# Windowed attention in pairs of windows: how the input is loaded and turned, the order of two steps on VectorE, and twelve matmuls without a reader

## The chip, the cores and the metric

The kernel runs on one core of a Trainium2 chip. The core has TensorE (PE, whose weight loads the profile shows as PEld), VectorE (DVE), ScalarE (ACT), GpSimd (POOL), SyncE (SP, which issues DMAs here) and 16 DMA engines. The metric is the device time of one execution in microseconds (us); lower is better. TensorE's clock has two levels, 1.2 and 2.4 GHz; the profile gives the granted clock as a share of the upper one, so 0.50 and 1.00.

## The reference

Sixteen images of 32x32 pixels and 128 channels, in fp32, go through two layers. The change touches the first half of the first layer alone, shifted window attention with a normalised residual:

```python
shifted = jnp.roll(x, (-SS, -SS), axis=(1, 2))
win = shifted.reshape(B, H_ // WS, WS, W_ // WS, WS, C).transpose(0, 1, 3, 2, 4, 5).reshape(-1, N, C)
qkv = (win @ qkv_w.T + qkv_bias).reshape(-1, N, 3, NH, hd).transpose(2, 0, 3, 1, 4)
q, k, v = (qkv[0], qkv[1], qkv[2])
...
attn = jnp.einsum('bhnd,bhmd->bhnm', _l2n(q), _l2n(k)) * scale
...
attn = attn + rpb[None]
...
attn = attn.reshape(-1, nW, NH, N, N) + ATTN_MASK[None, :, None]
attn = jax.nn.softmax(attn.reshape(-1, NH, N, N), axis=-1)
out = jnp.einsum('bhnm,bhmd->bhnd', attn, v).transpose(0, 2, 1, 3).reshape(-1, N, C)
out = out @ proj_w.T + proj_b
...
out = jnp.roll(out, (SS, SS), axis=(1, 2))
x = x + _ln(out, norm1_g, norm1_b)
```

The shift SS is 4; windows are 8x8 (N = 64 tokens), heads are 16 of 8 channels. What follows (an MLP with its own norm, a landmark attention with a pseudo-inverse, a mixture of experts) is left as it is.

## The kernel before

The kernel runs in stages with a barrier between them: set-up, attention (`phase_attention`), MLP, landmarks, pseudo-inverse, mixing, experts. The attention stage goes through 16 images of 8 pairs of windows; a pair has 128 tokens, one for each partition. It is software-pipelined by hand: in beat s each engine runs its piece for pairs near s, in an order that is written out, and waits for semaphores that count beats (`met`) or two beats (`unit`). There are 128 beats. Two beats share one projection, so an even and an odd beat differ.

PE in a beat: the scores of pair s+1 (L668) in bf16, from which DVE takes the row maxima; then, in an even beat, the transposes of q and k (L729), the transpose of the finished heads of pair s-2 (L712) and two transposes of the input of a later pair (L739, from `xw`); in an odd beat L712, the products for q and k (L752, with their bias L753) and the sixteen matmul instructions of the values (L757). Then in every beat the output projection (L718, L719), the transpose of the maxima of pair s+1 (L774), the turned scores of pair s (L680 with the maxima, L685 the fp32 scores) and the sums of pair s-1 over the values (L702). An fp32 matmul stands as two instructions in the trace.

ACT copies from PSUM (the turned input at L552, q and k at L569, the values at L581, the turned maxima at L523, the turned heads at L516) and takes the exponential of the turned scores (L531). POOL and DVE multiply one half each of the exponentials by the bias (L483, L604). DVE takes the row maxima (L609), after L604 in its order, normalises the heads (L594, L597) and computes the statistics of the norm. POOL also adds the norm's offset to the input (L478, from `xw` to `x1`) and adds the normalised result (L499).

SP issues all DMAs. The images lie in DRAM as 32x32 pixels, so a pair is loaded in 4 pieces (8 for the last two pairs of an image, which wrap around) and stored in as many: 40 loads (L453) and 40 stores (L465) an image. `xw` and `x1` have 8 places, one for each pair of an image: L478 writes a place of `x1` and so waits (`written`) until the store of 8 beats ago has landed, and SP's load of a place waits until L478 and L739 have read it.

Of the kernel before, what the change touches and what calls it, by code (L numbers as in the profile page):

```python
# [27 lines left out]
C = 128  # L28
P = 128
# [66 lines left out]
def build(nc, NB, A, out):  # L96

    _, _, _, KY, KX = window_constants()
    with ExitStack() as ctx:
# [235 lines left out]
        def phase_attention(c1, W):  # L335
            BF16 = mybir.dt.bfloat16

            def sb(name, shape, dt=F32):
# [4 lines left out]
            xw = sb("xw", [P, NP, C])  # L343
            xT = sb("xT", [P, 2, 4, N])
# [16 lines left out]
            x1 = sb("x1", [P, NP, C])  # L361
# [6 lines left out]
            x_in = [psig(f"x_in{p}", 1, 16) for p in range(NP)]  # L368
            stored = [psig(f"stored{p}", 1, 16) for p in range(NP)]
# [4 lines left out]
            xT_ps, xT_ok, qk_ps, qk_ok, sq_ok, ss_ok, ln_ok, seed_ok, qn_ok, tr_ps, kT_ok = (  # L374
                psig(k) for k in "xT_ps xT_ok qk_ps qk_ok sq_ok ss_ok ln_ok seed_ok qn_ok tr_ps kT_ok".split())
# [3 lines left out]
            class Pair:  # L379

                def __init__(self, b, p):
                    if isinstance(b, int):
                        b, p = b + p // NP, p % NP
                    else:
                        b, p = (b + p // NP if p // NP else b), p % NP
                    self.b, self.p = b, p
                    self.u, self.odd = p // 2, p % 2
# [25 lines left out]
            def landed(eng, q):  # L414
                if q.real():
                    eng.wait_ge(x_in[q.p].sem, 16 * PIECES[q.p] * (q.b + 1))

            def written(eng, q):

                if q.real():  # L420
                    eng.wait_ge(stored[q.p].sem, 16 * PIECES[q.p] * (q.b + 1))
# [16 lines left out]
            def beats(eng, body):  # L438

                for s in range(-6, NP * NB + 4):  # L440
                    body(Pair(0, s))

            with nc.Block() as block:
                @block.sync
                def _(sp):
                    def load(q):
                        if q.real():
                            met(sp, xb_ok, q - 8)
                            apart(sp)
                            unit(sp, xT_ps, q - 8)  # L450
                            apart(sp)
                            for q0, n, src in pieces(q, A["x"]):
                                sp.dma_start(xw[q0:q0 + n, q.p, :], src).then_inc(x_in[q.p].sem, 16)  # L453

                    for p in range(4):
                        load(Pair(0, p))

                    def beat(s):
                        load(s + 10)
                        q = s - 2  # L460
                        if q.real():
                            met(sp, x1_ok, q)
                            apart(sp)
                            for q0, n, dst in pieces(q, x1d):
                                sp.dma_start(dst, x1[q0:q0 + n, q.p, :]).then_inc(stored[q.p].sem, 16)  # L465

                    beats(sp, beat)
                    for p in range(NP):
                        written(sp, Pair(NB - 1, p))

                @block.gpsimd
                def _(gp):
                    def beat(s):
                        q = s + 4
                        if q.real():
                            landed(gp, q)
                            written(gp, q - 8)
                            gp.tensor_tensor(x1[:, q.p, :], xw[:, q.p, :], be1[:], ALU.add).then_inc(xb_ok.sem, 1)  # L478
# [6 lines left out]
                        if q.real():  # L485
# [13 lines left out]
                            gp.tensor_tensor(x1[:, q.p, :], x1[:, q.p, :], h1[:, q.odd, :], ALU.add).then_inc(x1_ok.sem, 1)  # L499
# [4 lines left out]
                def _(ac):  # L504
# [29 lines left out]
                    def even(s):  # L534
# [13 lines left out]
                        q = s + 6  # L548
                        if q.real():
                            unit(ac, xT_ps, q)  # L550
                            unit(ac, v_ps, q - 4)
                            ac.activation(xT[:, q.u % 2].rearrange("p w t -> p (w t)"), bank(5)[:, 0:2 * P], ACT.Copy)\  # L552
                                .then_inc(xT_ok.sem, 1)

                    def odd(s):
# [16 lines left out]
                        if q.real():  # L572
# [3 lines left out]
                                .then_inc(sq_ok.sem, 1)  # L576
                            unit(ac, v_ps, q)
                            met(ac, o_ps, q - 7)
                            for k in range(2):
                                half = slice(64 * k, 64 * k + 64)  # L580
                                i = ac.activation(vd[half, q.u, :, :, k, 0:HD],  # L581
                                                  bank(5)[half, 256:512].rearrange("p (w h d) -> p w h d", w=4, d=HD), ACT.Copy)
# [6 lines left out]
                def _(ve):  # L589
                    def beat(s):  # L590
                        q = s - 2
                        if q.real():
# [5 lines left out]
                                             rs[:].unsqueeze(2).to_broadcast([P, NH, HD]), ALU.mult).then_inc(on_ok.sem, 1)  # L598
                        q = s - 1
# [5 lines left out]
                        q = s + 1  # L605
                        if q.real():
                            met(ve, s_ps, q)
                            met(ve, mT_ps, q - 2)
                            ve.tensor_reduce(mx2[:, q.kind(), :].rearrange("p (j r) -> p j r", j=4)[:, :, 0:4],  # L609
                                             heads.rearrange("q j (g m) -> q j g m", g=4), X, ALU.max).then_inc(mx_ok.sem, 1)  # L610
# [39 lines left out]
                def _(pe):  # L650
# [71 lines left out]
                    def even(s):  # L722
# [10 lines left out]
                        q = s + 6  # L733
                        if q.real():
                            landed(pe, q)
                            landed(pe, q + 1)
                            unit(pe, v_ok, q - 2)
                            for a in range(2):
                                i = pe.transpose(bank(5)[:, P * a:P * a + P], xw[:, q.p + a, :], ident[:])  # L739
                            i.then_inc(xT_ps.sem, 1)  # L740

                    def odd(s):
                        out_first(s - 2)
                        q = s + 5
                        if q.real():
                            unit(pe, xT_ok, q)
                            unit(pe, kT_ok, q - 4)
                            unit(pe, qm_ok, q - 4, 4)
                            for a in range(2):
                                o = bank(4)[:, 2 * C * a:2 * C * a + 2 * C]  # L750
                                x = xT[:, q.u % 2, 2 * a:2 * a + 2].rearrange("p w t -> p (w t)")
# [3 lines left out]
                            for w in range(4):  # L755
                                for k in range(2):
                                    i = pe.matmul(bank(5)[half(k), 256 + N * w:256 + N * w + N], xT[:, q.u % 2, w, :],  # L757
# [1737 lines left out]
```

## Time and profile before

| | us |
|---|---|
| median of 3 runs | 3656.36 (3645.94 to 3657.8) |
| the profiled execution | 3647.87 |
| its span, first to last instruction | 3646.0 |
| first to last row maximum of the attention stage | 919.2 |
| busy in the span: PE, DVE, ACT, POOL | 3122.7, 2372.6, 1572.8, 1289.6 |

The difference between the profiled execution's time and its span, 1.9 us, lies around the program. A busy share is a mean over stages with different limits, so the attention stage has to be read by itself: which engine is busy in it, at which clock, and which wait ends last. The profile's slices of the span show the granted clock at about 0.5 to 0.8 in the attention stage, and near 1.0 in the two stages that follow.

### The profile page before, as it was taken

The numbers are of one execution on the slowest core, as the hardware profiler recorded it, in microseconds if no ns is written. First come the engines' busy times: TensorE is split into PE (matmuls) and PEld (weight loads), VectorE is DVE, ScalarE is ACT, GpSimd is POOL, SyncE is SP. The second block draws the span as 40 slices with busy tenths as digits, with TensorE's granted clock in tenths as the row PEclk, the third lists the DMA queues.
The fourth block names the chain that finished last, engine by engine and source line by source line (L and its number), as shares of the span: only waits on it lengthen the run. The fifth ranks groups of instructions, "written<-read, shape, count | busy, mean of one in ns | idle before, by whom it ended". The sixth has DMA issues, their size and how long they took to land. (4 is left out here: it accounts for less than half of the span.)

```text
span 3646.0 us, 97954 instructions
## 1 busy us (share of the span) xinstructions
PE 3122.7 (86%) x35943; PEld 2286.6 (63%) x35943; DVE 2372.6 (65%) x6126; ACT 1572.8 (43%) x3176; POOL 1289.6 (35%) x1616
## 2 busy tenths in 40 slices
PE   2899999999879979998888887878872999988887
PEld 1676666666657757777886565556551666655555
DVE  2656666566535568886776776666762777767676
ACT  1544554455434423333003332332321766766665
POOL 0444544454533311110001555554554000046565
PEclk9855565566579989999999887776875999999999
DMA  2000000000012210000000111111102434422222
GB/s 90 20 20 20 21 20 21 20 21 20 18 46 72 66 30 24 19 21 7 3 4 23 41 46 43 34 41 41 43 32 72 97 94 97 97 78 83 77 82 75
DMA packets 298400, 162.27 MB, mean 45 GB/s; under 512 B 98300, under 2 KB 289160, under 8 KB 297736
## 3 DMA queue, kind: packets, MB, share of 16 engines
q1 hardware_dynamic: 281608, 123.16, 12.4%
q0 software_dynamic: 16384, 33.59, 2.9%
q8 instruction: 266, 4.36, 0.5%
q14 instruction: 142, 1.16, 0.1%
HBM read 66.74 MB, written 71.30 MB: 38 GB/s over the span
## 5 line engine op out<-in xcount | busy, mean ns | idle before, releaser
L2308 DVE TENSOR_TENSOR e_glo<-e_g,e_ghi 128x512 f16<-128x512 f32 x540 | 374.1, 693 | 238.8 <-ACT e_ghi L2215 182.0
L2210 ACT ACTIVATE e_g<-psum,b 128x512 f32<-128x512 f32 x540 | 370.4, 688 | 266.3 <-PE psum L2364 236.4
L2194 POOL DMA_INDIRECT e_got<-ys_dram,e_idx x256 | 255.8, 999 | 586.9 <-DMA ys_dram<-e_yo 421.3
L2381 PE MATMUL psum<-w2hi,e_ghi 128*128 (+1 forms) x2160 | 395.9, 220 | 67.3 <-DVE e_glo L2308 57.7
L2383 PE MATMUL psum<-w2lo,e_ghi 128*128 (+1 forms) x2160 | 390.6, 219 | 1.1 <-issue 0.9
L2385 PE MATMUL psum<-w2hi,e_glo 128*128 (+1 forms) x2160 | 390.8, 219 | 0.0
L2381 PEld LDWEIGHTS psum<-w2hi,e_ghi 128*128 128x128 f16 x2160 | 210.7, 98 | 205.2 <-DVE e_glo L2308 94.2
L1743 POOL DMA_INDIRECT xs_dram<-m_xt,m_idxl x256 | 263.4, 1029 | 112.2 <-issue 72.7
L702 PEld LDWEIGHTS psum<-vd,pT 128*64 128x64 f32 x4096 | 202.2, 201 | 59.0 <-issue 33.8
L702 PE MATMUL psum<-vd,pT 128*64 128x18 f32 x4096 | 216.1, 257 | 21.0 <-POOL pT L483 21.0
L2383 PEld LDWEIGHTS psum<-w2lo,e_ghi 128*128 128x128 f16 x2160 | 211.3, 98 | 30.9 <-issue 0.8
L2215 ACT ACTIVATE e_ghi<-psum,b 128x512 f16<-128x512 f32 x334 | 227.8, 682 | 0.0
L2385 PEld LDWEIGHTS psum<-w2hi,e_glo 128*128 128x128 f16 x2160 | 211.5, 98 | 0.9 <-issue 0.9
L478 POOL TENSOR_TENSOR x<-xw,be 128x128 f32<-128x128 f32 x128 | 62.7, 490 | 401.1 <-DMA x_dram<-x 342.5
L483 POOL TENSOR_TENSOR pT<-pT,rpbx 128x512 f32<-128x512 f32 x128 | 166.0, 1297 | 104.0 <-ACT pT L531 103.9
L2029 PEld LDWEIGHTS psum<-m_zd,m_p1T 128*128 128x128 f32 x1024 | 147.5, 222 | 86.1 <-issue 57.4
L2029 PE MATMUL psum<-m_zd,m_p1T 128*128 128x34 f32 x1024 | 154.4, 301 | 41.9 <-issue 26.7
L594 DVE RECIPROCAL rs<-psum 128x16 f32<-128x16 f32 x128 | 32.9, 257 | 234.2 <-PE psum L702 234.0
L1978 PE MATMUL psum<-m_klm,m_qT 128*128 128x512 f32 x256 | 182.4, 805 | 0.0
L1759 ACT ACTIVATE m_p1T<-psum 128x512 f32<-128x512 f32 x128 | 76.4, 597 | 219.7 <-PE psum L1970 150.6
L531 ACT ACTIVATE pT<-psum 128x512 f32<-128x512 f32 x256 | 139.0, 596 | 46.9 <-PE psum L685 46.2
L609 DVE TENSOR_REDUCE mx<-psum 128x16 f16<-128x1024 f32 x128 | 155.6, 1216 | 4.3 <-PE psum L668 4.3
(332 smaller groups left out, 7945.2 us busy)
## 6 DMA issues: line engine op xcount, KB each, us to landing
ys_dram<-e_yo SPq DMA_DIRECT2D x71, 256.0 KB
f_xm<-x_dram SPq DMA_DIRECT2D x32, 256.0 KB
mid_dram<-f_xm SPq DMA_DIRECT2D x32, 256.0 KB
l_t<-mid_dram SPq DMA_DIRECT2D x16, 512.0 KB
m_t<-mid_dram SPq DMA_DIRECT2D x16, 512.0 KB
res_dram<-m_rest SPq DMA_DIRECT2D x16, 512.0 KB
e_acc<-res_dram SPq DMA_DIRECT2D x32, 256.0 KB
out_dram<-e_acc SPq DMA_DIRECT2D x32, 256.0 KB
```

Of the source, the lines that this page charges most:

```text
L483: gp.tensor_tensor(p, p, e, ALU.mult).then_inc(pe_ok.sem, 1)
L702: i = pe.matmul(bank(7)[half(w), 2 * (HD + 1) * h:2 * (HD + 1) * (h + 1)], pT[:, q.odd, j, w, N * g:N * g + N], vd[:, q.u, 2 * q.odd + w, ...
L1743: gp.indirect_dma_start(out=xs, out_offset=bass.IndirectOffsetOnAxis(idxl[w.odd][:, k, t:t + 1], 0), in_=xt16[w.odd][:, t].rearrange("p h ...
L1978: pe.matmul(bank(2 + q.r), qT[q.odd][:, q.t * P:(q.t + 1) * P], klm[q.odd][:].rearrange("p h l -> p (h l)"), start=True, stop=True)\
L2029: i = pe.matmul(bank(6)[:, n * h:n * h + n], p1T[:, j.r, h, :], zd[j.odd][:, h].rearrange("p a d -> p (a d)"), start=True, stop=True)
L2194: gp.indirect_dma_start(out=got[:, q % 2, k, t, :], out_offset=None, in_=ys, in_offset=bass.IndirectOffsetOnAxis(idx[:, q // 2, i:i + 1], 0))\
L2210: ac.activation(g32[:, c % 4, :], bank(c % 4), ACT.Gelu, bias=bias, scale=1.0 / WSCALE)\
L2215: ac.activation(ghi[:, c % 4, :], bank(c % 4), ACT.Gelu, bias=bias, scale=1.0 / WSCALE)\
L2308: ve.tensor_tensor(glo[:, c % 4, :], g32[:, c % 4, :], ghi[:, c % 4, :], ALU.subtract)\
L2381: pe.matmul(o, ghi[:, c % 4, g], w2hi[:, e, f, :], start=first and t == 0, stop=False, skip_group_check=True)
L2383: pe.matmul(o, ghi[:, c % 4, g], w2lo[:, e, f, :], start=False, stop=False, skip_group_check=True)
L2385: i = pe.matmul(o, glo[:, c % 4, g], w2hi[:, e, f, :], start=False, stop=True, skip_group_check=True)
```

## The change

- The host rolls the images and lays them out by pairs. `x` comes as [image, token, pair, channel], and a second input `xT` holds the same data turned, [image, channel, token]. Both are loaded by image, in two DMAs, into two places each (`xT` and `xw` by image, even and odd). The transposes L739 and the copy L552 go.
- The load of image b is issued 12 beats ahead of its first beat, images 0 and 1 at the start.
- `x1` has 16 places instead of 8; stores are as before, 40 an image.
- The values' products move from the odd beat to the even one, into the place of the transposes, and their copy on ACT follows in the odd beat behind it.
- DVE takes the row maxima ahead of its bias product.
- In the second beat of each image, ahead of the transpose of the maxima, PE runs twelve matmuls of `ident16` with 512 columns of `selk`, both fp16, into bank 7; the output is overwritten unread.

The diff, cut to its core (the rest follows from the new shapes):

```diff
-            xw = sb("xw", [P, NP, C])
-            xT = sb("xT", [P, 2, 4, N])
+            xw = sb("xw", [P, 2, NP, C])
+            xT = sb("xT", [P, 2, 2 * NP, N])
...
-            x1 = sb("x1", [P, NP, C])
+            x1 = sb("x1", [P, 2, NP, C])
...
                 def _(sp):
-                    def load(q):
-                        if q.real():
-                            met(sp, xb_ok, q - 8)
-                            apart(sp)
-                            unit(sp, xT_ps, q - 8)
-                            apart(sp)
-                            for q0, n, src in pieces(q, A["x"]):
-                                sp.dma_start(xw[q0:q0 + n, q.p, :], src).then_inc(x_in[q.p].sem, 16)
+                    def load(b):
+
+                        met(sp, xb_ok, Pair(b - 2, 7))
+                        unit(sp, v_ps, Pair(b - 2, 6))
+                        unit(sp, qk_ps, Pair(b - 2, 6))
+                        apart(sp)
+                        sp.dma_start(xT[:, b % 2], A["xT"][b]).then_inc(x_in[b % 2].sem, 16)
+                        sp.dma_start(xw[:, b % 2], A["x"][b]).then_inc(x_in[b % 2].sem, 16)
...
                     def beat(s):
-                        load(s + 10)
+                        n = s + 12
+                        if n.p == 0 and n.real() and n.b >= 2:
+                            load(n.b)
...
                             landed(gp, q)
-                            written(gp, q - 8)
+                            written(gp, q - 16)
...
-                        q = s + 6
-                        if q.real():
-                            unit(ac, xT_ps, q)
-                            unit(ac, v_ps, q - 4)
-                            ac.activation(xT[:, q.u % 2].rearrange("p w t -> p (w t)"), bank(5)[:, 0:2 * P], ACT.Copy)\
-                                .then_inc(xT_ok.sem, 1)
...
+                        q = s + 1
+                        if q.real():
+                            met(ve, s_ps, q)
+                            met(ve, mT_ps, q - 2)
+                            ve.tensor_reduce(mx2[:, q.kind(), :].rearrange("p (j r) -> p j r", j=4)[:, :, 0:4],
+                                             heads.rearrange("q j (g m) -> q j g m", g=4), X, ALU.max).then_inc(mx_ok.sem, 1)
                         q = s - 1
                         if q.real():
                             met(ve, pr_ok, q, 2)
...
                         out_first(s - 2)
-                        q = s + 6
+                        q = s + 4
                         if q.real():
                             landed(pe, q)
-                            landed(pe, q + 1)
                             unit(pe, v_ok, q - 2)
-                            for a in range(2):
-                                i = pe.transpose(bank(5)[:, P * a:P * a + P], xw[:, q.p + a, :], ident[:])
-                            i.then_inc(xT_ps.sem, 1)
+                            for w in range(4):
+                                for k in range(2):
+                                    i = pe.matmul(bank(5)[half(k), N * w:N * w + N], xT[:, q.r, 2 * q.p + w, :],
+                                                  wqkT[:, 2 * C + 64 * k:2 * C + 64 * k + 64], start=True, stop=True)
+                            i.then_inc(v_ps.sem, 1)
...
                             met(pe, mx_ok, q)
                             met(pe, mT_ok, q - 1)
                             met(pe, on_ok, q - 3)
+                            if s.p == 1 and s.real():
+                                for _ in range(12):
+                                    pe.matmul(bank(7), ident16[:], selk[:].rearrange("p a b t -> p (a b t)")[:, 0:512],
+                                              start=True, stop=True)
                             pe.transpose(bank(7)[:, 448:512].bitcast(F16), mx2[:, q.kind(), :], ident16[:]).then_inc(mT_ps.sem, 1)
...
+    img = np.roll(I["x"], (-SS, -SS), (1, 2)).reshape(-1, 4, WS, 2, 2, 2, 4, C)
+    pairs = img.transpose(0, 1, 3, 4, 5, 2, 6, 7).reshape(-1, NP, P, C)
...
-        "x": f(I["x"]).reshape(-1, T, C),
+        "x": f(pairs.swapaxes(1, 2)), "xT": f(pairs.reshape(-1, T, C).swapaxes(1, 2)),
```

## Rows read from the trace of the kernel before

**Rows 1.** Windows of the stage: stretch, length, busy us (instructions) by engine, clock, DMA.

```profile
88.62:1007.83 919.21, 853.34 (x14442) 613.42 (x14442) 568.53 (x1252) 460.08 (x1251) 437.96 (x743) 0.61 0.07 20
```

**Rows 2.** Same view, sum of the eleven stretches at the high clock.

```profile
sum 170.68, PE 138.71 PEld 101.33 DVE 135.23 ACT 117.32 POOL 88.28; mean PE 12.61 PEld 9.21 DVE 12.29 ACT 10.67 POOL 8.03
```

**Rows 3.** Same view, sum of the eleven low stretches.

```profile
sum 725.12, PE 695.33 PEld 499.44 DVE 421.66 ACT 331.48 POOL 345.87; mean PE 63.21 PEld 45.40 DVE 38.33 ACT 30.13 POOL 31.44
```

**Rows 4.** Same view, two beats at the high clock, two at the low.

```profile
123.72:134.14 10.42, 9.25 (x230) 6.67 (x230) 9.44 (x21) 7.26 (x21) 6.72 (x11) 1.00 0.07 19
...
187.72:203.11 15.39, 15.03 (x242) 10.85 (x242) 8.29 (x20) 7.37 (x21) 5.70 (x11) 0.50 0.06 18
```

**Rows 5.** Same view, 4.0 us ahead of four of the eleven falls.

```profile
404.99:408.99 4.00, 3.33 (x105) 2.59 (x104) 2.92 (x8) 3.74 (x10) 0.82 (x2) 1.00 0.04 12
...
524.46:528.46 4.00, 0.94 (x50) 0.64 (x49) 1.43 (x5) 2.32 (x7) 0.01 (x1) 1.00 0.06 16
...
736.08:740.08 4.00, 3.05 (x95) 2.24 (x98) 3.43 (x9) 3.28 (x10) 1.70 (x4) 1.00 0.09 25
...
787.28:791.28 4.00, 2.58 (x55) 2.06 (x51) 3.74 (x9) 3.36 (x9) 1.23 (x3) 1.00 0.07 18
```

**Rows 6.** Timeline at 144: start, us, engine, instruction, count, [idle before, its releaser].

```profile
144.22 0.45 POOL L478 TENSOR_TENSOR x<-xw,be 128x128 f32<-128x128 f32 x1 [2.83 <-DMA x_dram<-x]
...
145.94 0.36 PE L702 MATMUL psum<-vd,pT 128*64 128x18 f32 x6 [2.68 <-POOL pT L483]
```

**Rows 7.** Waits of the stage: who for whom, us, times, longest.

```profile
POOL x L478 <- DMA x_dram<-x: 342.5, 111, 5.8
```

**Rows 8.** Lines of the load and store: ns min/median/max, first to last start.

```profile
L453 SPq DMA_DIRECT2D xw<-in_x x640: 627/673/1387, 66.0 to 965.1; - x160
...
L465 SPq DMA_DIRECT2D x_dram<-x x640: 615/656/1369, 116.8 to 1033.5; - x160
```

**Rows 9.** Windows, sum of the 4.0 us ahead of eleven rises.

```profile
sum 44.00, PE 43.99 PEld 30.37 DVE 29.96 ACT 21.46 POOL 17.07; mean PE 4.00 PEld 2.76 DVE 2.72 ACT 1.95 POOL 1.55
```

**Rows 10.** DMA view, 48 to 60 us, one load of 2560 KB.

```profile
DMA packets 144, 2.62 MB, mean 218 GB/s; under 512 B 16, under 2 KB 16, under 8 KB 16
```

**Rows 11.** Timeline of PE, two beats at the low clock.

```profile
189.06 0.63 PE L739 MATMUL psum<-ident,xw 128*128 128x128 f32 x2
...
189.69 0.80 PE L718 MATMUL psum<-projT,onT 128*128 128x128 f32 x2
...
197.72 1.12 PE L757 MATMUL psum<-wqkT,xT 128*64 128x64 f32 x16
...
198.77 0.80 PE L718 MATMUL psum<-projT,onT 128*128 128x128 f32 x2
```

**Rows 12.** Timeline, two beats at the high clock.

```profile
126.14 0.69 PE L757 MATMUL psum<-wqkT,xT 128*64 128x64 f32 x16
...
126.76 0.49 PE L718 MATMUL psum<-projT,onT 128*128 128x128 f32 x2
...
130.83 0.41 PE L739 MATMUL psum<-ident,xw 128*128 128x128 f32 x2
...
131.31 0.49 PE L718 MATMUL psum<-projT,onT 128*128 128x128 f32 x2
...
132.07 0.10 PEld L774 LDWEIGHTS psum<-ident,mx 128*128 128x128 f16 x1 [0.25 <-DVE mx L609]
```

**Rows 13.** Timeline of PE in the next stage, fp16 matmuls around a rise.

```profile
1042.49 0.63 PE L981 MATMUL psum<-f_xl,f1hi 128*128 128x512 f16 x1
...
1042.91 0.63 PE L982 MATMUL psum<-f_xh,f1lo 128*128 128x512 f16 x1
...
1048.33 0.38 PE L980 MATMUL psum<-f_xh,f1hi 128*128 128x512 f16 x1
...
1048.54 0.38 PE L981 MATMUL psum<-f_xl,f1hi 128*128 128x512 f16 x1
```

**Rows 14.** Timeline of PE ahead of the fall at 740.08.

```profile
737.51 0.23 PE L774 MATMUL psum<-ident,mx 128*128 128x128 f16 x1 [0.43 <-DVE mx L609]
```

More of the change, by code:

```diff
@@ L367, in phase_attention @@
             psig = lambda name, per=1, by=1: signal("w_" + name, per, by)
-            x_in = [psig(f"x_in{p}", 1, 16) for p in range(NP)]
-            stored = [psig(f"stored{p}", 1, 16) for p in range(NP)]
+            x_in = [psig(f"x_in{r}", 2, 16) for r in range(2)]
+            stored = [psig(f"stored{p}", 1, 16) for p in range(2 * NP)]
             (s_ps, mx_ok, mT_ps, mT_ok, t_ps, pe_ok, o_ps, pd_ok, rs_ok, on_ok, onT_ps, onT_ok, v_ps, v_ok, pj_ps, st_ok, mv_ok, h_ok, ve_ok, rstd_ok,
@@ L373, in phase_attention @@
                  "xb_ok x1_ok hr_ok").split())
-            xT_ps, xT_ok, qk_ps, qk_ok, sq_ok, ss_ok, ln_ok, seed_ok, qn_ok, tr_ps, kT_ok = (
-                psig(k) for k in "xT_ps xT_ok qk_ps qk_ok sq_ok ss_ok ln_ok seed_ok qn_ok tr_ps kT_ok".split())
+            qk_ps, qk_ok, sq_ok, ss_ok, ln_ok, seed_ok, qn_ok, tr_ps, kT_ok = (
+                psig(k) for k in "qk_ps qk_ok sq_ok ss_ok ln_ok seed_ok qn_ok tr_ps kT_ok".split())
             pr_ok = psig("pr_ok", 2)
@@ L387, in __init__ @@
                     self.b, self.p = b, p
-                    self.u, self.odd = p // 2, p % 2
+                    self.u, self.odd, self.r = p // 2, p % 2, b % 2
                 def real(self):
@@ L438, in beats @@
             def beats(eng, body):
-                for s in range(-6, NP * NB + 4):
+                for s in range(-5, NP * NB + 4):
                     body(Pair(0, s))
@@ L464, in beat @@
                             for q0, n, dst in pieces(q, x1d):
-                                sp.dma_start(dst, x1[q0:q0 + n, q.p, :]).then_inc(stored[q.p].sem, 16)
+                                sp.dma_start(dst, x1[q0:q0 + n, q.r, q.p, :]).then_inc(stored[NP * q.r + q.p].sem, 16)
                     beats(sp, beat)
-                    for p in range(NP):
-                        written(sp, Pair(NB - 1, p))
+                    for p in range(2 * NP):
+                        written(sp, Pair(NB - 2, p))
                 @block.gpsimd
@@ L498, in beat @@
                             met(gp, hr_ok, q)
-                            gp.tensor_tensor(x1[:, q.p, :], x1[:, q.p, :], h1[:, q.odd, :], ALU.add).then_inc(x1_ok.sem, 1)
+                            gp.tensor_tensor(x1[:, q.r, q.p, :], x1[:, q.r, q.p, :], h1[:, q.odd, :], ALU.add).then_inc(x1_ok.sem, 1)
                     beats(gp, beat)
@@ L754, in odd @@
                             i.then_inc(qk_ps.sem, 1)
-                            for w in range(4):
-                                for k in range(2):
-                                    i = pe.matmul(bank(5)[half(k), 256 + N * w:256 + N * w + N], xT[:, q.u % 2, w, :],
-                                                  wqkT[:, 2 * C + 64 * k:2 * C + 64 * k + 64], start=True, stop=True)
-                            i.then_inc(v_ps.sem, 1)
                     def beat(s):
```

25 lines of the change are left out of this document (11 added, 14 removed).

## The prediction, made before the changed kernel was run

> **What bounds the kernel now.** I read the clock of the attention stage first. From the first to the last row maximum (127 of the 128 beats) the stage takes 919.2 us at a mean clock of 0.61 [rows 1], so for 128 beats I reckon 926. The clock has two levels there: eleven stretches at 1.00, 170.7 us together [rows 2], and low stretches of 725.1 us [rows 3] (the 23.4 us left over lie ahead of the first stretch that the trace lists; the mean counts them as 1.00, I leave them aside). The beats go two by two, an even and an odd one. At the high clock two beats take 10.42 us, at the low one 15.39 [rows 4]. There PE is busy for 15.03 of 15.39: the low stretches are bound by PE. At the high clock PE is busy for 9.25 and DVE for 9.44 of 10.42: both are close to the end.
>
> So what decides is why the clock falls. I looked at the last 4.0 us ahead of each of the eleven falls. In seven PE was busy for 0.94 to 2.58 of them, in four for 3.05 to 3.33 [rows 5]. The seven each hold one long gap of PE. One of them: POOL waits 2.83 us for an old store of x1 (L478), its bias product L483 stands behind that in its queue, and PE's sums L702 wait 2.68 us for the product [rows 6]. In most of the seven it is such a store, in the others a load of xw. POOL's waits for stores come to 342.5 us in the stage [rows 7].
>
> The stores are late because SP is. It issues 640 loads of 673 ns and 640 stores of 656 ns [rows 8], so 40 x 0.673 + 40 x 0.656 = 53.2 us an image. At the low clock an image takes 4 x 15.39 = 61.6 us, and SP keeps up. At the high clock it takes 4 x 10.42 = 41.7 us, and SP falls behind until POOL and PE stand. The queue of issues thus pushes the clock down whenever it has come up; the low clock is the price, more than the stall.
>
> The clock rises out of unbroken work: in the 4.0 us ahead of ten rises in this stage, and of one just behind it, PE is busy for 43.99 of 44.00 us [rows 9].
>
> **Part by part.** *Loads.* 40 issues become two, of 512 KB each. SP then has 40 x 0.656 + 2 x 0.67 = 27.6 us an image, under 41.7. The two loads of a later image stand in SP's queue ahead of the stores of the same beat; they wait for xb_ok, v_ps and qk_ps of the image before last, which POOL and PE have signalled a beat or more before SP gets there (the store of the beat before needs later work of POOL). They are issued 7 beats before PE wants them: 35 us at 5 us a beat. One bulk load of 2.62 MB of weights lies within 12 us [rows 10], so 1 MB takes under 5 us by that row, and 12 as an upper bound; both are hidden. *Stores.* x1 has 16 places, not 8: POOL waits for a store of 16 beats ago. With SP at 27.6 us that wait goes, and with it the seven stalls. POOL's own work is 6.72 of 10.42 us [rows 4], so nothing of it is late next.
>
> *Transposes and copy.* PE loses two transposes (L739) and ACT the copy L552; ACT is busy 7.26 of 10.42 us, so its part is worth nothing. The 16 value products L757 move from the odd beat to the place of the transposes. Low clock: the odd beat loses 198.77 - 197.72 = 1.05 us; the even one had 189.69 - 189.06 = 0.63 there and now has 1.05, so +0.42 [rows 11]. Two beats: 15.39 - 0.63 = 14.76. High clock: the odd beat loses 126.76 - 126.14 = 0.62; the even one gets 0.62 for 131.31 - 130.83 = 0.48, +0.14 [rows 12]. What waits at that place waits as before: the products need ACT's copy of the values of the pair before, as the transposes did.
>
> *Maxima ahead of the bias product.* At the high clock the transposed maxima (L774) wait for DVE in the even beat, by 0.25 us at the weight load [rows 12], 0.12 of it on the matmul; this goes. The product that is put back (L604) is wanted by PE's sums alone, which stand behind the maxima and the turned scores in PE's queue. So PE has 10.42 - 0.62 + 0.14 - 0.12 = 9.82 us for two beats. DVE has 9.44 us of work, with waits on its own results on top. Ends: 9.82 (PE sets it) and 10.42 (DVE sets it and gains nothing); I take 10.1, midway, as both engines are near it, so 5.05 us a beat. At the low clock the maxima hide behind PE either way.
>
> *Twelve fp16 matmuls an image.* Each is 128x512. Back to back at the low clock such matmuls stand 0.43 us apart, at the high one 0.21 to 0.22 [rows 13], so 12 are 5.1 us low and 2.6 us high. They sit in an odd beat behind waits that were there before, and no reader waits for them. High: the odd beat loses 0.62 us of PE's work and DVE's is the same, so some 0.5 us of the burst hide and 2.1 show; low: 5.1 us, as PE is the bound. In the nearest rows, nine such matmuls run at the low clock, and the next ones, a few us later, at the high one [rows 13]. I take it that the clock is high at the end of each burst.
>
> *Start.* The first product of the stage stands behind SP's issues, a transpose and a copy; image 0 comes as 1 MB instead of eight small pieces. Ends +3 and -8 us; I take -4.
>
> **The sum.** The four falls without a stall lie in 170.7 us at the high clock. In one of them L774 stood 0.43 us for the maxima [rows 14], which the new order takes away; three in 170.7 us leave one fall per 57 us. Ten rises in 725.1 us are one per 72.5 us. If the clock is high at the burst and then falls and rises at these rates (taken as chances per us), the share at the high clock runs from 1 to 0.44 + 0.56 x exp(-t/31.9); over 47.5 us its mean is 0.73, at the end 0.57. The eight beats take 8 / (0.73/5.05 + 0.27/7.38) = 44.2 us, the burst 0.57 x 2.1 + 0.43 x 5.1 = 3.4: 47.6 us an image, 761 for 16. The stage: 926 - 761 = 165 us less, and 4 at the start: 169. The profiled execution took 3647.87 us, 8.5 below the median of 3656.36; it gives 3479, which I round to 3480.
>
> **Rivals.** *The clock stays up.* With the stalls gone it may never fall: the products in the even beat thicken the stretch in which the fall of [rows 14] lay. 16 x (40.4 + 2.1) = 680 us: 3647.9 - 246 - 4 = 3398. Four falls without a stall speak against it. The Trainium skill, "TensorE: Matmul & The Clock Gate", section "Why this matters for your kernels", asks only that PE has no long idle gaps between bursts, and by that rule this rival would be the forecast; the four falls at 3.05 to 3.33 us of work in 4.0 disagree with it.
>
> *The burst does nothing.* The clock then rises by chance as before, and the high share is 0.44: 8 / (0.44/5.05 + 0.56/7.38) = 49.1, with the burst 0.44 x 2.1 + 0.56 x 5.1 = 3.8, 52.9 us an image, 846: 3647.9 - 80 - 4 = 3564.
>
> *Slower: the low clock everywhere.* Now all the wide products lie in the odd beat; the change spreads them over both. If the spread work never raises the clock and the burst does not either, an image is 4 x 14.76 + 5.1 = 64.1 us, 1026 for 16: 3647.9 + 100 - 4 = 3744. It decides once the high share is below about 0.22: there 8 beats and burst take 8 / (0.22/5.05 + 0.78/7.38) + 4.4 = 57.9 us, as 919.2 / 127 x 8 now. Against it speaks the rise behind the nine fp16 matmuls.
>
> *The change does not unload SP* (big loads land late, or stores queue behind them). Then PE stands once an image for some us and the clock falls there: near the second rival, 3560.
>
> **How the numbers follow.** Forecast 0.58; the clock stays up 0.20; burst without effect or loads late 0.14; low everywhere 0.06; no net change 0.02. The range reaches from 3398 to 3564, from one rival to the other, and leaves out the slower case and the tails: I put 3398 to 3565. What a measurement of this kernel can tell from no change is about 0.3%, 11 us. Faster 0.91, same 0.02, slower 0.07.
>
> **What would show it.** POOL's L478 no longer waits for stores; SP's issues fall by 600. Two beats take 9.8 to 10.4 us at the high clock and 14.8 at the low. A burst in each image ends at the high clock; the mean clock of the stage rises from 0.61 to between 0.8 and 0.9. Wrong would be: low stretches behind bursts, falls behind new gaps of PE at a load, or two beats at the high clock above 10.4 us because DVE, not PE, carries them.

## The result, and the profile after

The changed kernel takes 3418.37 us in the median of 10 runs (3404.49 to 3429.91), the kernel before 3649.47 (3639.26 to 3672.96) beside it: a ratio of 0.936 with a 95% interval of 0.9335 to 0.9384. The forecast was 3480, 62 us too slow. The profiled execution took 3415.58 us, its span 3413.8, 232.2 under that of before. Of these, 227.7 lie between the first and the last row maximum (919.2 to 691.55), 4.1 ahead of the first, and 0.4 behind the last. So the gain lies in the attention stage.

Windows of the changed kernel: the whole stage, its two long low stretches, the long high one, then two beats at the high clock and two at the low one (columns as in [rows 1]: busy us of PE, PEld, DVE, ACT and POOL, then clock, DMA share and GB/s).

```profile
84.50:776.05 691.55, 626.66 (x14511) 446.78 (x14511) 562.02 (x1250) 439.46 (x1192) 454.70 (x743) 0.96 0.11 36
246.17:270.06 23.89, 23.54 (x355) 17.01 (x354) 14.94 (x34) 11.43 (x30) 12.84 (x21) 0.50 0.16 55
423.66:447.56 23.90, 23.54 (x355) 17.05 (x354) 14.98 (x34) 11.43 (x30) 12.86 (x21) 0.50 0.16 55
447.56:765.00 317.44, 285.73 (x6913) 204.58 (x6912) 267.84 (x597) 207.88 (x565) 218.06 (x358) 1.00 0.11 36
290.38:300.20 9.82, 8.86 (x228) 6.57 (x229) 8.81 (x21) 6.98 (x20) 7.47 (x13) 1.00 0.31 111
250.66:265.62 14.96, 14.61 (x234) 10.49 (x233) 8.70 (x20) 7.10 (x21) 7.51 (x12) 0.50 0.05 13
```

The mean clock is 0.96, against 0.61 in [rows 1]. It is low for 23.89 + 23.90 us in the midst of the stage and for 11.05 at its end, from 765.00 to 776.05, where the pipeline runs empty: 58.8 us, against 725.1 in [rows 3]. The trace lists no clock for the 14.9 us ahead of 99.40, and the mean counts them as 1.00. Two beats take 9.82 us at the high clock and 14.96 at the low one, against 10.42 and 15.39 in [rows 4]. PE's busy share at the high clock is hardly higher than before (8.86 of 9.82, or 0.90; before 9.25 of 10.42, or 0.89).

SP's waits, by who released it, in the changed kernel from 90 to 760 us (total us, times, longest):

```profile
SPq L126 <- POOL x L501: 251.9, 105, 40.8
```

The same view of the kernel before, from 90 to 1010 us:

```profile
SPq L126 <- POOL x L499: 21.7, 8, 6.5
```

SP had next to no pause in the 919 us of before: from 117 to 971 us no gap between two of its issues is over 0.52 us. Now it waits for 252 of 670. POOL's add to the input (L480 now) no longer waits for stores, against 342.5 us in [rows 7].

### The profile page after: what moved, and what is told of

The parts are those of the page before. It is cut to its first block and busy times, and to the rows that moved or that the text cites. A ratio compares the mean times of both kernels' runs of the same rounds, so it can differ in the third digit from the quotient of the medians.

```text
span 3413.8 us, 97179 instructions
## 1 busy us (share of the span) xinstructions
PE 2907.9 (85%) x36007; PEld 2130.4 (62%) x36007; DVE 2364.8 (69%) x6126; ACT 1552.7 (45%) x3112; POOL 1306.8 (38%) x1616
## 5 line engine op out<-in xcount | busy, mean ns | idle before, releaser
L1818 DVE RECIPROCAL m_r<-psum 128x8 f32<-128x8 f32 x128 | 26.2, 205 | 183.4 <-PE psum L2028 155.7
L700 PEld LDWEIGHTS psum<-vd,pT 128*64 128x64 f32 x4096 | 138.5, 145 | 23.7 <-issue 23.6
L700 PE MATMUL psum<-vd,pT 128*64 128x18 f32 x4096 | 151.5, 218 | 0.2 <-issue 0.2
L992 PEld LDWEIGHTS psum<-f2T,f_gl 128*128 128x128 f32 x1024 | 131.9, 192 | 21.0 <-issue 7.5
```

The costliest lines, as they stand in the source:

```text
L700: i = pe.matmul(bank(7)[half(w), 2 * (HD + 1) * h:2 * (HD + 1) * (h + 1)], pT[:, q.odd, j, w, N * g:N * g + N], vd[:, q.u, 2 * q.odd + w, ...
```

## The experiments

The kernel before was timed anew on each chip (medians 3655 to 3712 us, by chip), so I compare ratios, and the length of the stage from first to last row maximum. A "fall" here is one of the clock, apart from that of the drain, when the stage's last projections are done. Two controls ran the changed kernel itself:

> The changed kernel itself again, as the measure for the runs beside it on the same chip: ratio to the kernel before 0.932 to 0.940.

> The changed kernel once more, as the measure for the two runs beside it on the same chip: ratio to the kernel before 0.932 to 0.940.

They gave 0.9337 (0.9306 to 0.9369) with a stage of 696.2 us, and 0.9292 (0.9259 to 0.9325) with 692.2. With the first profile, three executions of the changed kernel show 2, 4 and 2 falls in 617.8, 604.2 and 617.8 us at the high clock: one per 230 us.

**The burst, taken away and put into the kernel before.** Twice without it in the changed kernel, the second time beside a control:

```diff
-                            if s.p == 1 and s.real():
-                                for _ in range(12):
-                                    pe.matmul(bank(7), ident16[:], selk[:].rearrange("p a b t -> p (a b t)")[:, 0:512],
-                                              start=True, stop=True)
```

> The changed kernel without its twelve fp16 matmuls an image. Theory A (the stalls behind SP's queue pushed the clock down; once they are gone it stays up nearly everywhere by itself): no stalls of PE for stores or loads, two beats of 9.82 us, the burst's 2.45 us an image saved (39 us), but a low stretch lasts until a chance rise and not until the next burst; with two falls in 640 us that is a few low stretches of some 70 us: 3380 to 3460. Rival B (the burst alone holds the clock up): mean clock of the attention stage near 0.5 to 0.6, 64 times 14.7 us for two beats: 3620 to 3670.

> The changed kernel without the burst again, now beside the changed kernel on one chip. The burst costs 2.45 us in each of 16 images, 39 us; without it a low stretch lasts until a chance rise. If the low stretches stay under 39 x 3 = 117 us longer in total (a low us loses a third of a us), it is faster without: ratio 0.925 to 0.934. If they get longer than that: above the changed kernel's.

Ratios 0.9275 (0.9242 to 0.9307) and 0.9279 (0.9227 to 0.9331); the control on the same chip as the second has 0.9292. Window of the stage, first run without the burst:

```profile
84.60:761.30 676.70, 617.25 (x14319) 452.73 (x14319) 556.88 (x1250) 439.99 (x1192) 455.22 (x743) 0.92 0.12 37
```

The second run without the burst:

```profile
82.50:799.40 716.90, 663.57 (x14319) 484.38 (x14319) 554.65 (x1251) 441.00 (x1192) 458.15 (x743) 0.80 0.11 35
```

The control beside it:

```profile
82.70:774.90 692.20, 627.18 (x14511) 444.27 (x14511) 562.08 (x1250) 438.94 (x1192) 453.30 (x743) 0.96 0.11 36
```

The 0.92 counts the first 49.3 us as 1.00, for which the trace lists no clock; two beats take 14.96 us there, as in low stretches, so the mean is nearer 0.88. Without the burst the clock is then lower (0.88 and 0.80, against 0.95 in the control beside them, counted alike, and 0.93 in the first one), and the stage lies once 15 us under the control's and once 25 over it. The burst costs 16 x 2.45 = 39 us (a beat with it takes 7.62 us, one without 5.17). On balance the runs can't tell it from nothing.

What the burst does for the clock differs by kernel. The first burst after each of the two low stretches, in the changed kernel's first profile (PE's timeline):

```profile
275.52 2.76 PE L771 MATMUL psum<-selk,ident 128*128 128x512 f16 x12
...
452.94 2.76 PE L771 MATMUL psum<-selk,ident 128*128 128x512 f16 x12
```

The clock had risen 5.5 and 5.4 us before them, at 270.06 and 447.56. In the two controls three of the six rises behind a fall lie within a burst and three some 4 to 5 us ahead of one. With the value products back in the odd beat (below) all eight do lie within one.

The same twelve matmuls in the kernel before:

```diff
                             met(pe, on_ok, q - 3)
+                            if s.p == 1 and s.real():
+                                for _ in range(12):
+                                    pe.matmul(bank(7), ident16[:], selk[:].rearrange("p a b t -> p (a b t)")[:, 0:512],
+                                              start=True, stop=True)
```

> The kernel before with the twelve matmuls alone. Theory A: the clock comes up once an image but SP still needs 53.2 us for its 80 issues an image, so PE stands and the clock falls again; an image cannot take under 53.2 us: 3580 to 3680. Rival B (the burst alone holds the clock up, stalls or not): attention stage near 700 us, 3420 to 3480.

Ratio 0.9992 (0.9967 to 1.0017). Window of its stage:

```profile
89.60:1007.40 917.80, 806.23 (x14634) 552.53 (x14634) 566.48 (x1252) 457.45 (x1252) 435.73 (x743) 0.73 0.07 20
```

Its waits, POOL for the stores:

```profile
POOL x L478 <- DMA x_dram<-x: 363.7, 116, 5.8
```

The clock rose (0.73 against 0.61; 409.6 us at the high level against 170.7) and the stage did not move: 917.8 against 919.2. POOL waits longer, and behind the first beats PE stands 31 times for over 0.8 us; of the 20 falls 19 follow such a gap within 4 us. What bound the stage of before was then not the clock.

**The kernel before with a fill in each beat.** Three unread fp16 matmuls of 256 columns, at the place where PE waits for the exponentials, raise the clock in another way:

```diff
                         unit(pe, qm_ok, q, 4)
+                        if (q - 1).real():
+                            if q.odd:
+                                unit(pe, qk_ok, q + 3)
+                            for _ in range(3):
+                                pe.matmul(bank(4)[:, 0:256], ident16[:], selk[:].rearrange("p a b t -> p (a b t)")[:, 0:256],
+                                          start=True, stop=True)
```

> The kernel before with nothing changed but three fp16 matmuls of 256 columns that nobody reads at the start of each beat, as in the filled kernel without the burst. That filling held the clock up through the whole attention stage there, in the changed kernel. Theory I (the clock falls for thin work, and SP's 53.2 us of issues an image are a second bound of their own): the clock is high more often than in the kernel before, yet an image takes 53 us or more and PE waits for stores and loads: attention stage 850 to 900 us, ratio 0.98 to 0.995. Rival (the clock alone decides): two beats near 10.4 us, the stage near 670: ratio 0.93.

Ratio 0.9987 (0.9966 to 1.0008), and once more the same stage, in its window:

```profile
89.00:1006.60 917.60, 845.65 (x14823) 586.47 (x14823) 567.02 (x1252) 457.99 (x1252) 437.60 (x743) 0.68 0.07 20
```

Its waits, of POOL for the stores and of SP, from 90 to 1005 us:

```profile
POOL x L478 <- DMA x_dram<-x: 370.4, 115, 5.8
...
SPq L126 <- POOL x L499: 15.7, 6, 6.2
```

Stages of 919.2, 917.8 and 917.6 us at mean clocks of 0.61, 0.73 and 0.68, with an SP that pauses for some 16 to 22 us in each, at the stage's two ends: the queue of issues sets this stage. SP's timeline in the kernel before shows why the 53.2 us an image of the prediction were too few (start, us, instruction, count):

```profile
131.44 2.85 SPq L465 DMA_DIRECT2D x_dram<-x  x4
134.47 5.46 SPq L453 DMA_DIRECT2D xw<-in_x  x8
140.05 2.85 SPq L465 DMA_DIRECT2D x_dram<-x  x4
143.08 2.88 SPq L453 DMA_DIRECT2D xw<-in_x  x4
146.09 2.81 SPq L465 DMA_DIRECT2D x_dram<-x  x4
```

Four stores stand for 2.85 us, 0.71 each and not the 0.656 of [rows 8], as some 0.04 us lie between two issues; between two groups lie another 0.1 to 0.2 us (134.47 - 134.29 = 0.18). The stage itself gives 919.2 / 127 x 8 = 57.9 us an image.

**The loads alone.** The changed kernel with its value products back in the odd beat, the old order on DVE and no burst, so that the host layout, the two loads an image and the 16 places of x1 are left (first PE's products, with ACT's copy moved along, then DVE's order; the burst goes as above):

```diff
                         out_first(s - 2)
-                        q = s + 4
-                        if q.real():
-                            landed(pe, q)
-                            unit(pe, v_ok, q - 2)
-                            for w in range(4):
...
-                            i.then_inc(v_ps.sem, 1)
...
                             i.then_inc(qk_ps.sem, 1)
+                            unit(pe, v_ok, q - 2)
+                            for w in range(4):
...
+                            i.then_inc(v_ps.sem, 1)
...
-                        q = s + 1
-                        if q.real():
-                            met(ve, s_ps, q)
-                            met(ve, mT_ps, q - 2)
...
                             ve.tensor_tensor(p, p, e, ALU.mult).then_inc(pd_ok.sem, 1)
+                        q = s + 1
+                        if q.real():
+                            met(ve, s_ps, q)
+                            met(ve, mT_ps, q - 2)
...
```

> The input by image and the 16 places of x1 alone: the changed kernel with the value products back in the odd beat, DVE's old order and no burst. Theory A in its first form (stalls alone decide): no stalls, hardly a fall, two beats 10.4 us, the attention stage 670 to 700 us: ratio 0.93 to 0.94. Theory H (stalls and thin stretches decide together; without stalls the clock still falls as in the four falls of before that had none, one in some 43 us, and rises by chance, one in 72.5): high for 0.37 of the time, two beats 13 us on average, the stage about 830: ratio 0.97 to 0.98.

Ratio 1.0067 (1.0036 to 1.0099): a little slower than before, and far from both expectations. Windows of the stage, of two beats at the low clock, and of a rise that does not last:

```profile
83.30:1047.90 964.60, 908.94 (x14320) 648.98 (x14320) 531.65 (x1252) 444.70 (x1190) 404.11 (x743) 0.51 0.08 26
331.00:346.46 15.46, 14.67 (x229) 10.51 (x228) 8.43 (x21) 7.09 (x20) 6.44 (x13) 0.50 0.04 11
159.53:162.94 3.41, 2.43 (x55) 1.98 (x55) 2.28 (x4) 3.27 (x9) 2.42 (x3) 1.00 0.04 10
```

SP's wait in this kernel:

```profile
SPq L126 <- POOL x L501: 525.5, 121, 39.5
```

PE's timeline there, the two waits in two beats at the low clock:

```profile
300.68 0.42 PE L709 MATMUL psum<-ident,on 128*128 128x128 f32 x1
301.53 0.80 PE L715 MATMUL psum<-projT,onT 128*128 128x128 f32 x2 [0.43 <-ACT onT L518]
...
306.50 0.47 PE L709 MATMUL psum<-ident,on 128*128 128x128 f32 x1 [0.36 <-DVE on L594]
```

SP now waits for 525 us, no store stalls POOL, and still the time is above that of before: the clock is low for 946 of 965 us. Taking the transposes away gained nothing at the low clock: two beats take 15.46 us, against 15.39 in [rows 4]. In the kernel before, the transposes stood where PE now waits 0.43 us for the turned heads:

```profile
188.84 0.42 PE L712 MATMUL psum<-ident,on 128*128 128x128 f32 x1
```

The projection starts 301.53 - 300.68 = 0.85 us behind the transpose of the heads, and 189.69 - 188.84 = 0.85 before [rows 11]: the transposes of the input lay within a wait. The 0.36 us for the heads to be normalised, in the odd beat, were there before as well. Undoing the queue without keeping the clock up only brings forward the second bound, which lay beside the first: 919 us by SP, 965 by PE at the low clock. Why the clock hardly rises here is not shown; the three parts that are left out (order, place of the products, burst) were put back two at a time, in the runs without one of them, but not singly.

**The value products back in the odd beat, all else changed** (the products of the diff above):

> The changed kernel with the sixteen value products back in the odd beat, everything else as changed. Theory A (the stalls were what pushed the clock down): the odd beat gains 0.62 us, the even one loses some 0.13, two beats 10.3 us in place of 9.82, 64 times: 31 us more than the changed kernel, ratio 0.943 to 0.947, and as few low stretches. Rival E (spreading the products is what keeps the clock up): 8 or more falls in the attention stage, low until the next burst, some 200 us low: ratio 0.96 to 0.975.

Ratio 0.9593 (0.9543 to 0.9643). Windows of the stage, and of the 4.0 us ahead of one of its seven falls:

```profile
83.90:892.50 808.60, 726.21 (x14511) 508.43 (x14511) 559.25 (x1250) 440.50 (x1190) 460.00 (x743) 0.79 0.10 31
313.93:317.93 4.00, 3.26 (x89) 2.50 (x89) 3.61 (x8) 3.80 (x11) 3.07 (x7) 1.00 0.03 6
```

PE's waits in it, in the empty place:

```profile
PEld psum L715 <- ACT onT L518: 52.3, 64, 0.9
```

The stage is 808.6 - 696.2 = 112 us longer than the control's. Two beats take 10.31 us at the high clock and 15.45 at the low, 0.49 more in both; over 64 pairs of beats that is 31 us. The rest is clock: 341 us low, with no gap of PE over 0.8 us behind the first beats. The rival that was named before the run, that the spread keeps the clock up, thus came out, though not by its sizes (it had 200 us low).

**The old order on DVE, all else changed** (the last two edits of that diff):

> The changed kernel with DVE's bias product ahead of the maxima again. Theory A: the even beat waits 0.1 to 0.4 us for the maxima, two beats 9.9 to 10.2 us in place of 9.82, 64 times: 5 to 25 us more, 3424 to 3445, and the clock still mostly high. Rival C (the order is what keeps the clock up, since the wait for the maxima thins PE's work): falls return, one in some 50 us, low until the next burst: 3470 to 3520.

Ratio 0.9455 (0.9396 to 0.9513), a stage of 747.1 us, 55 over the control of the same chip; its window:

```profile
83.30:830.40 747.10, 685.25 (x14512) 479.53 (x14512) 569.78 (x1251) 440.43 (x1192) 451.26 (x743) 0.86 0.11 34
```

Two beats at the high clock take 9.94 us, 0.12 more than in the changed kernel, which is just what the order was reckoned at; over 64 that is 8 us. The other 47 go with the clock: six falls, and 214.6 us low. The rival named before the run, that the order keeps the clock up, came out here too.

**x1 with the wait for a store of 8 beats ago:**

```diff
-                            written(gp, q - 16)
+                            written(gp, q - 8)
```

> The changed kernel, but POOL waits for the store of 8 beats ago as before, not of 16. Theory A (SP's lateness was the cause, not the number of places): with 40 issues an image the store of 8 beats ago has landed: within 0.3% of the changed kernel, 3418. Rival D (the 16 places are what removed the stalls): POOL waits for stores again, falls behind them: 3480 to 3560.

Ratio 0.9312 (0.9254 to 0.9371), not told apart from the control on that chip (0.9292). Its waits for stores, in all:

```profile
POOL x L480 <- DMA x_dram<-x: 36.9, 29, 2.6
```

The longest such wait is 2.6 us, and behind the first beats no gap of PE exceeds 0.86 us. With SP relieved the second set of places is worth little by the ratio, but a cost of about 1% isn't excluded: the profiled execution has five falls and a stage of 722.1 us, 30 over the control's.

**SP loaded again.** The input of the later images in 40 pieces an image, issued 20 beats ahead, all else changed:

```diff
-                        sp.dma_start(xw[:, b % 2], A["x"][b]).then_inc(x_in[b % 2].sem, 16)
+                        if b < 2:
+                            sp.dma_start(xw[:, b % 2], A["x"][b]).then_inc(x_in[b % 2].sem, 16)
...
+                        m = s + 20
+                        if m.real() and m.b >= 2:
+                            met(sp, xb_ok, m - 16)
+                            apart(sp)
+                            w = 32 if m.p < 6 else 16
+                            for q0 in range(0, P, w):
+                                sp.dma_start(xw[q0:q0 + w, m.r, m.p, :], A["x"][m.b][q0:q0 + w, m.p, :]).then_inc(x_in[m.r].sem, 16)
```

> The changed kernel, but xw comes again in 4 or 8 pieces a pair, 40 loads an image, issued 20 beats ahead (images 0 and 1 as changed); xT still in one load. SP then has 40 x 0.66 + 40 x 0.67 + 0.34 = 53.5 us of issues an image. Theory A (SP's issues are what stalls PE and lowers the clock): an image cannot take less than 53.5 us, so the attention stage comes to 840 to 900 us, with stalls for stores or loads and the clock low for long: ratio 0.98 to 1.0. Rival F (the transposes, the order or the places did it): as the changed kernel, ratio 0.936 to 0.94.

Ratio 0.9543 (0.9503 to 0.9583), a stage of 770.1 us, 74 over the control's 696.2, and short of the 840 to 900 that were expected. Window of the stage:

```profile
84.30:854.40 770.10, 686.27 (x14511) 482.76 (x14511) 559.56 (x1251) 440.59 (x1192) 457.28 (x743) 0.85 0.12 32
```

Its waits, PE's for the load of the turned input, which now queues behind pieces, and SP's:

```profile
PEld psum L760 <- DMA xT<-in_xT: 24.2, 4, 9.2
...
SPq L126 <- POOL x L488: 19.5, 2, 12.2
SPq L126 <- POOL x L509: 5.2, 4, 2.1
```

The pieces (L469) and stores in its SP timeline, and the pieces' line (ns as in [rows 8]):

```profile
401.53 1.75 SPq L469 DMA_DIRECT2D xw<-in_x  x4
403.40 5.26 SPq L475 DMA_DIRECT2D x_dram<-x  x8
...
L469 SPq DMA_DIRECT2D xw<-in_x x540: 310/421/2058, 94.8 to 784.1; - x180
```

SP has next to no pause again (from 111 to 833 us no gap between two issues over 1.1 us), and PE stands three times for 5 to 9 us. The expectation missed by the price of an issue: a piece takes 0.42 us in the median here, not the 0.67 of [rows 8]. In the stage 540 pieces take 263.4 us of SP, against 411.3 for 609 before, which is 148 us less; the stage is 919.2 - 770.1 = 149 us shorter. A queue without a pause again sets the length.

**A fill in place of the burst.** Since waits of 0.3 to 0.5 us stand in each beat of the changed kernel, three unread fp16 matmuls of 256 columns go there, into columns that are free at the time, and the twelve go:

```diff
                         unit(pe, qm_ok, q, 4)
+                        if q.p >= 0 and (q - 1).real():
+                            if not q.odd:
+                                free = bank(5)[:, 256:512]
+                            else:
+                                unit(pe, qk_ok, q + 3)
+                                free = bank(4)[:, 0:256]
+                            for _ in range(3):
+                                pe.matmul(free, ident16[:], selk[:].rearrange("p a b t -> p (a b t)")[:, 0:256],
+                                          start=True, stop=True)
...
-                            if s.p == 1 and s.real():
-                                for _ in range(12):
...
```

> The changed kernel without the burst; instead three fp16 matmuls of 256 columns that nobody reads (0.32 us at the high clock) at the start of each beat, where PE waits 0.38 to 0.49 us for the exponentials. Theory G (the falls that are left come from the thin stretch of sums and that wait): no fall in the attention stage, two beats still 9.8 to 9.9 us, the stage 640 to 650 us in place of 692: ratio 0.922 to 0.926. Rival: the matmuls delay the scores, 0.3 us a beat, 41 us: the stage near 690, ratio 0.935, or the falls stay.

3344.26 us and a ratio of 0.9143 (0.9113 to 0.9173), against 0.9337 for the control on the same chip: 2.1% under the change, the best of all, and better than expected. Windows of the stage and of two beats:

```profile
83.40:717.20 633.80, 620.78 (x14701) 442.16 (x14701) 555.22 (x1251) 439.55 (x1192) 451.11 (x743) 0.99 0.13 40
620.00:629.81 9.81, 9.68 (x235) 6.93 (x235) 8.84 (x21) 6.98 (x20) 7.28 (x13) 1.00 0.08 21
```

PE's timeline around a fill:

```profile
301.83 1.11 PE L709 MATMUL psum<-vd,pT 128*64 128x18 f32 x32
302.87 0.50 PE L668 MATMUL psum<-selk,ident 128*128 128x256 f16 x3
303.31 0.30 PE L675 MATMUL psum<-kT,qm 32*128 32x64 bf16 x16
```

The same place in the changed kernel:

```profile
300.20 0.30 PE L666 MATMUL psum<-kT,qm 32*128 32x64 bf16 x16 [0.38 <-ACT pT L533]
```

The fill takes the place of a wait (PE is busy for 9.68 of 9.81 us, before the fill 8.86 of 9.82), costs nothing at the high clock, and there is no fall until the drain. The stage is 62 us shorter than the control's; 39 of these are the burst. That the fill ends the falls, and not the burst's absence, is seen from the two runs without a burst: each of them shows three falls. At the low clock a fill has a price: in the kernel before, two beats with it take 16.5 us there, against 15.39 in [rows 4].

## Why the prediction was right and wrong, point by point

*Sign, range and place* held: faster, within 3398 to 3565, all of it in the attention stage, 4.1 us at the start (4 taken). POOL's wait for stores went, and SP's issues fell from 1280 to 672. Sign and range are in part luck, as the change lifts two bounds at once: by the account of the stalls and the clock the loads alone were expected at 0.93 to 0.98, and they came out at 1.0067.

*"The queue of issues thus pushes the clock down whenever it has come up; the low clock is the price, more than the stall"* is the step that failed. At a clock of 0.61, 0.68 or 0.73 the stage of before takes 918 to 919 us. SP's issues were the bound by themselves, and the clock decided only how much of it PE spent standing. The sum of [rows 8] (53.2 us an image) hid this: it left out the time between issues, and came out under the 57.9 that the stage shows; at the low clock SP was then not keeping up with time to spare, as the prediction had it, but making up what it was behind. That the clock falls behind stalls held in those kernels, but it isn't why the time was long.

*"The four falls without a stall ... leave one fall per 57 us"* failed with it. It was one per 230. The prediction took away the one fall at L774 and kept three as if spread and order had no more to do with it. Without the spread there are seven falls in 467.6 us at the high clock, without the order six in 532.5, and behind the first beats no gap of PE is over 0.8 us in the one, or 0.9 in the other. Falls without a stall thus hang on how PE's work is laid out in the beat; that thin places in it are the cause is my reading. The spread by itself was priced at nothing and the order at 0.12 us a pair of beats; they are worth 112 and 55 us of the stage, mostly by the clock. Their effects don't add: without both and the burst the stage is 272 us longer than the control's on that chip.

*The mis-sized terms.* With 58.8 of 691.55 us low (0.085, where 0.27 was taken) eight beats take 8 / (0.915/5.05 + 0.085/7.38) = 41.5 us, not 44.2: 43 us in 16 images. Two beats are at their PE end, 9.82, where 10.1 was taken, and 14.96 at the low clock instead of 14.76: 8 / (0.915/4.91 + 0.085/7.48) = 40.5, another 17. The burst shows 2.45 us, not a mean of 3.4: 15. So 761 becomes 686 for 128 beats, 681 for the 127 measured; 691.55 is 10 more. Some 5 of these lie in the 14.9 us ahead of the first listed stretch, if they ran at the low clock, as the first control lists them to 98.33; the rest I have not assigned. The mean clock of the stage, 0.96, lies above the 0.8 to 0.9 that was to show the forecast right.

*DVE as the end at 10.42* fell: it is busy for 8.81 of 9.82 us, less than the 9.44 taken from [rows 4]. *The low clock's 14.76* was nearly right, but not because 0.63 us were free: without the value products in the place of the transposes two beats are at 15.45 and 15.46, and PE waits there instead.

*The burst* ends at the high clock, as said, but both low stretches of the first profile had ended over 5 us before one. As the ground for the forecast (a share at the high clock of 0.73 with it, 0.44 without) it failed: without it the share was 0.77 and 0.61 in the two profiles, and the time can't be told from that with it.

*The rivals.* The result, 3418, lies nearer to "the clock stays up" (3398) than to the forecast. That rival had no fall at all, where two, four and two came. "Low clock everywhere" was given 0.06 and for a wrong reason: spreading the products was to bring it about. It did happen in the kernel that did *not* spread them, at 964.6 us of stage; had the change been the loads alone, this rival's low clock would have been the outcome.

The last 4.0 us ahead of the changed kernel's two falls, and two stretches that were followed by none (windows):

```profile
242.17:246.17 4.00, 3.21 (x101) 2.30 (x101) 3.48 (x10) 2.66 (x8) 2.86 (x6) 1.00 0.08 22
419.66:423.66 4.00, 3.20 (x102) 2.30 (x101) 3.48 (x10) 2.66 (x8) 2.86 (x6) 1.00 0.08 21
341.25:345.25 4.00, 3.21 (x69) 2.49 (x66) 3.74 (x10) 3.40 (x9) 3.12 (x5) 1.00 0.32 114
688.00:692.00 4.00, 3.25 (x89) 2.45 (x89) 3.52 (x8) 2.88 (x10) 3.11 (x6) 1.00 0.05 14
```

A beat of the fill kernel in the same view:

```profile
315.50:319.50 4.00, 3.88 (x112) 2.94 (x113) 3.67 (x10) 3.30 (x8) 2.75 (x6) 1.00 0.73 274
```

```profile
L452 SPq DMA_DIRECT2D xT<-in_xT x16: 328/340/360, 68.4 to 683.9; - x16
L453 SPq DMA_DIRECT2D xw<-in_x x16: 426/432/444, 68.8 to 684.2; - x16
L467 SPq DMA_DIRECT2D x_dram<-x x640: 615/661/1560, 111.1 to 802.3; - x160
```

Why the old layout's pieces cost more to issue was not tried.
